# Edge gathers of a four-layer graph network: one tile in 96 brought in row by row by the sync engine, with slots granted earlier

## The chip, the cores and the metric

One core of one Trainium2 chip. The metric is the device time of one execution in microseconds, lower is better.

## The reference

Four graph layers run one after another on 6250 nodes of 128 features. Each takes a row of features for every edge's source and sums weighted rows into the edge's destination. There are 206,250 edges, sorted by destination; 206,250 = 1611 tiles of 128 and one part of a tile.

```python
def reference(x, src, dst, edge_type_32, edge_weight, edge_weight1, ...):
    # layer 0: three attention terms, messages are a three-layer perceptron of h[src]
    # layer 1: softmax over edges of leaky_relu(a_src[src] + a_dst[dst]), sums h[src] * weight
    # layer 2: agg = segment_sum(h[src] * norm, etype * n_nodes + dst), then a weight per relation
    # layer 3: xw[src] * norm, segment_sum over dst, batch norm, relu
    x = _layernorm(x + _L0_gnn_ref(x, src, dst, ...), axis=-1)
    x = _layernorm(x + _L1_gnn_ref(x, edge_index, ...), axis=-1)
    x = _layernorm(x + _L2_gnn_ref(x, src, dst, edge_type_32, edge_weight1, ...), axis=-1)
    x = _layernorm(x + _L3_gnn_ref(x, edge_index, edge_weight, ...), axis=-1)
    return x
```

## The kernel before

A setup (build_tiles_and_tables) lays out the edges in TILES = 1612 tiles of 128 edges and makes tables that say for each pair of a tile and a block of nodes which window of the accumulator and which slot of the ring it uses. Then four edge stages follow, each with a finishing stage over the nodes behind it: attention_edges, softmax_edges, relation_edges and convolution_edges.

In an edge stage the five engines run side by side and are held together by semaphores:

- POOL (GpSimd) runs gather_rows: one indirect DMA a tile, which brings the 128 rows of features of the tile's sources from a table in DRAM into a slot of `rows`. A slot is one of RING = 32, four tiles are a group (GRP = 4), so the ring holds 8 groups of the 403. Before group g it waits for `slot_free`, g - 7 grants, from the ninth group on.
- SP (the sync engine) runs pace_gathers, one round for each group g, written out without a loop. It waits until the consumers are done with group g - 8 (the count `used`, compared with a number from the table free_all, of which it loads eight at a time into registers), grants the slots (`slot_free`), then waits until group g - 1 has landed (`gathered`) and hands it on (`rows_ready`). `used` is `summed`, counted by PE, in three stages and `taken`, counted by ACT, in relation_edges.
- The consumers work in some 502 groups of four pairs a stage, more than the 403 groups of tiles, since a tile can belong to two blocks. ACT copies terms (L1019 and L1497) or rows (L1901) out of the ring after waiting for `rows_ready`; in the last stage PE waits for it itself (L2246). DVE makes the one-hot matrices and weights, PE multiplies them with the rows (L1071, L1548, L1953, L2246), DVE adds the products up in `acc` (L915). ACT also loads a few rows of tables for each group by DMA (L935, L1864), at addresses from a register.
- The tables of slots and windows are loaded into registers of the engines that use them (L814, L838).

The core of SP's round:

```python
        if RING_GROUPS <= g < GATHERS:
            at = g - RING_GROUPS
            if at % 8 == 0:
                sp.load(regs, sh.free_all[0:1, at:at + 8])
            sp.wait_ge(used, regs[at % 8])
            sp.sem_inc(slot_free, 1)
        if g > 0:
            sp.wait_ge(sh.gathered[(g - 1) % RING_GROUPS], gathered_count(layer, g - 1))
            sp.sem_inc(rows_ready, 1)
```

Of the kernel before, what the change touches and what calls it, by code (L numbers as in the profile page):

```python
# [24 lines left out]
I32 = mybir.dt.int32  # L25
# [7 lines left out]
P = 128  # L33
N = 6250
# [10 lines left out]
RING = RING_GROUPS * GRP  # L45
HALF = WIN // 2
# [17 lines left out]
TROW = 136  # L64

# [137 lines left out]
SCRATCH = 19632  # L203


def build_tiles_and_tables(nc, sh, w, packed, win_dram, slot_dram, need_dram, block_dram):
# [5 lines left out]
    with ExitStack() as ctx:  # L212
# [46 lines left out]
        last_i, last_f = carve("scratch", [ROWS, 1], I32), carve("scratch", [ROWS, 1])  # L259
# [20 lines left out]
        need_i = carve("acc", [CHUNKS, P // GRP], I32)  # L280
        free_i = carve("acc", [1, GATHERS], I32)
        assert homes["scratch"][1] <= SCRATCH and homes["acc"][1] <= WINDOWS * AROW
        win_i = carve("scratch", [CHUNKS, P], I32)
        assert homes["scratch"][1] <= SCRATCH
# [243 lines left out]
        def _(act):  # L528
            act.dma_start(last_i, w["dst"].rearrange("(a b) -> a b", b=ROW)[:, ROW - 1:ROW],
# [34 lines left out]
        def _(v):  # L564
# [58 lines left out]
            then(v.tensor_copy(last_f, last_i))  # L623
# [227 lines left out]
def slots_of(eng, nc, sh, name, row=None, ahead=False):  # L851
    return Table(eng, nc, f"{name}_slot", sh.slot_all if row is None else row, RING - 1, ahead)

# [13 lines left out]

def gathered_count(layer, g):


    per_layer = len(range(g % RING_GROUPS, GATHERS, RING_GROUPS))
    return (layer * per_layer + g // RING_GROUPS + 1) * 16 * GRP


def gather_rows(pool, sh, layer, table, rows, slot_free):


    for g in range(GATHERS):
# [1608 lines left out]
```

## Time and profile before

| | |
|---|---|
| median of 3 runs | 8990.32 us (8986.67 to 8994.18) |
| the profiled execution | 8991.44 us, span 8989.5 us |
| busy: PE, PE's weight loads, DVE, ACT, POOL | 56%, 45%, 52%, 21%, 70% |
| mean granted clock of TensorE | 0.605 |
| first to last gather of the four edge stages | 189 to 2228, 2454 to 4472, 4620 to 6682 and 6818 to 8836 us |

Busy time leaves out register, semaphore and DMA-issuing instructions, except POOL's indirect DMAs. "issue" as what ended an idle time means that the engine waited for nothing that the profile shows. A duration behind SPq or ACTq is that of an instruction of the engine's sequencer.

### The profile page before, as it was taken

Reading aid. Unit: us, or ns where it says so; the run is one execution under the profiler, and the core shown is the slowest. Engines: PE = TensorE matmul, PEld = TensorE weight load, DVE = VectorE, ACT = ScalarE, POOL = GpSimd, SP = SyncE. Lnnn points to the kernel's source line nnn. Section 1 sums busy time; section 2 is a strip of 40 time slices with the busy share of each in tenths; the row PEclk is TensorE's granted clock in tenths of the full one; section 3 lists DMA queues with packets and bytes.
Section 4 is the critical chain, followed back from the end, with each engine's and each line's share of the span. In section 5 each row is a group of like instructions: output and inputs, shape, how many; then the busy total and the mean of one; then the engine's idle time right before and its main releaser. Section 6 shows DMA issues by size and latency. Waiting matters only on the chain. (4 is left out here: it accounts for less than half of the span.)

```text
span 8989.5 us, 168254 instructions
## 1 busy us (share of the span) xinstructions
PE 5037.8 (56%) x27621; PEld 4088.3 (45%) x27622; DVE 4678.7 (52%) x17826; ACT 1898.6 (21%) x9775; POOL 6248.5 (70%) x6530
## 2 busy tenths in 40 slices
PE   4665666565755555555526666666664444444443
PEld 3554555454644444444425656565653222222222
DVE  5555555555455555555555555555554444444445
ACT  1222222222122222222144444444430000000000
POOL 2777777776177777777637777777755777777772
PEclk7555555555755555555558888888886555555555
DMA  4222222222122222222232222222222222222222
GB/s 124 63 63 63 63 63 63 63 63 59 55 64 64 64 64 64 64 64 64 59 81 67 68 67 68 67 67 67 67 71 64 52 53 52 53 52 52 53 53 75
DMA packets 418933, 575.71 MB, mean 64 GB/s; under 512 B 128303, under 2 KB 306929, under 8 KB 418101
## 3 DMA queue, kind: packets, MB, share of 16 engines
q0 software_dynamic: 208192, 443.77, 21.2%
q10 hardware_dynamic: 135531, 79.84, 3.0%
q1 hardware_dynamic: 75086, 50.94, 2.0%
q14 instruction: 107, 0.88, 0.0%
q8 instruction: 17, 0.28, 0.0%
HBM read 541.03 MB, written 33.08 MB: 64 GB/s over the span
## 5 line engine op out<-in xcount | busy, mean ns | idle before, releaser
L883 POOL DMA_INDIRECT rows<-table_rows,src_all x3224 | 3053.8, 947 | 994.0 <-issue 982.1
L883 POOL DMA_INDIRECT rows<-table,src_all x1612 | 1548.8, 961 | 574.1 <-issue 491.0
L883 POOL DMA_INDIRECT rows<-x,src_all x1612 | 1571.8, 975 | 491.1 <-issue 491.1
L915 DVE TENSOR_TENSOR acc<-acc,out 128x129 f32 (+2 forms) x6012 | 1687.5, 281 | 166.6 <-DVE acc L915 1.1
L2246 PE MATMUL out<-rows,S 128*32 x4008 | 923.3, 410 | 1109.9 <-SPq L902 1083.9
L2246 PEld LDWEIGHTS out<-rows,S 128*32 128x32 f32 x4008 | 565.7, 157 | 1467.5 <-issue 1341.6
L1953 PE MATMUL per_base<-S,still 128*128 128x128 f32 x4016 | 683.9, 324 | 760.5 <-issue 501.7
L1071 PE MATMUL out<-rows,S 128*128 x4008 | 1009.5, 430 | 113.5 <-DVE S L1101 69.1
L1548 PE MATMUL out<-rows,S 128*64 x4008 | 972.7, 422 | 164.0 <-DVE S L1591 105.7
L1953 PEld LDWEIGHTS per_base<-S,still 128*128 128x128 f32 x4016 | 599.8, 229 | 826.3 <-issue 675.1
L1071 PEld LDWEIGHTS out<-rows,S 128*128 128x128 f32 x4008 | 870.2, 320 | 156.5 <-issue 155.3
L1548 PEld LDWEIGHTS out<-rows,S 128*64 128x64 f32 x4008 | 777.1, 220 | 207.0 <-issue 205.5
L1901 ACT COPY still<-rows 128x128 f32 x2016 | 507.0, 298 | 1187.0 <-SPq L902 999.8
L2261 DVE TENSOR_TENSOR one_hot<-rel_all,iota 128x128 f32<-128x128 f32 (+1 forms) x502 | 145.7, 290 | 1124.4 <-PE out L2246 1107.2
L1937 PE MATMUL summed_ps<-T,w_base 128*128 128x128 f32 x4016 | 679.1, 339 | 0.8 <-ACT T L1916 0.8
L1937 PEld LDWEIGHTS summed_ps<-T,w_base 128*128 128x128 f32 x4016 | 643.4, 251 | 10.8 <-ACT T L1916 1.0
L1998 DVE TENSOR_REDUCE plain<-coef_ps 128x32 f32<-128x96 f32 x502 | 129.0, 257 | 769.1 <-PE coef_ps L1929 748.3
L1019 ACT COPY terms_of<-rows 128x9 bf16 x2012 | 270.9, 200 | 1118.8 <-SPq L902 1006.7
L2347 ACT ACTIVATE own<-y (+1 forms) x7 | 6.7, 952 | 2097.2 <-DVEq L2390 2097.2
L1497 ACT COPY terms_of<-rows 128x3 bf16 x2012 | 264.3, 196 | 863.3 <-SPq L902 760.3
L1093 DVE TENSOR_REDUCE z<-zps 128x12 f32<-128x36 f32 x502 | 97.7, 195 | 669.5 <-PE zps L1058 663.3
L1563 DVE TENSOR_REDUCE z_all<-zps 128x12 f32 (+1 forms) x502 | 85.4, 170 | 668.7 <-PE zps L1534 654.8
(313 smaller groups left out, 5688.6 us busy)
## 6 DMA issues: line engine op xcount, KB each, us to landing
rows<-table_rows,src_all POOLq DMA_INDIRECT x3224
types<-types_tiled ACTq DMA_DIRECT2D x506, 64.0 KB
l_rel_rows<-rel_tiled ACTq DMA_DIRECT2D x1010, 32.0 KB
rows<-table,src_all POOLq DMA_INDIRECT x1612
rows<-x,src_all POOLq DMA_INDIRECT x1612
x<-x_all SPq DMA_DIRECT2D x14, 448.0 KB, 2.7
table<-acc ACTq DMA_DIRECT2D x7, 476.0 KB, 3.2
table_rows<-table ACTq DMA_DIRECT2D x7, 476.0 KB, 3.2
```

Source lines behind the costliest of these rows:

```text
L883: pool.indirect_dma_start(out=rows[:, t % RING, :], out_offset=None, in_=table[:, :], in_offset=bass.IndirectOffsetOnAxis(ap=sh.src_all[:, ...
L915: ins = v.tensor_tensor(to, to, out[0:rows, m % 2, u, 0:width], ALU.add)
L1019: ins = act.copy(terms_of[:, b, u, :], flat_bf[:, bass.ds(slot * (2 * TROW) + 2 * (D + 1), 9)])
L1071: mm = pe.matmul(out[:, b, u, 0:AROW], S[:, b, u].rearrange("p k d -> p (k d)"), flat[:, bass.ds(slot * TROW, AROW)], start=True, stop=True)
L1497: ins = act.copy(terms_of[:, b, u, :], flat_bf[:, bass.ds(slot * (2 * TROW) + 2 * (D + 1), 3)])
L1548: mm = pe.matmul(out[0:2 * WIN, b, u, 0:AROW], S[:, b, u].rearrange("p k d -> p (k d)"), flat[:, bass.ds(slot * TROW, AROW)], start=True, ...
L1901: ins = act.copy(still[:, b, u, :], flat[:, bass.ds(slot * D, D)])
L1937: mm = pe.matmul(summed_ps[:, b, 0:2 * GRP * HALF], w_base[:, k, :], T[:, b, k].rearrange("p g u d -> p (g u d)"), start=k == 0, stop=k == ...
L1953: mm = pe.matmul(per_base[:, b, u, :], still[:, b, u, :], S[:, b, u].rearrange("p k d -> p (k d)"), start=True, stop=True)
L1998: on(v.tensor_reduce(plain[:], coef_ps[:].rearrange("p (s k) -> p k s", s=3), axis=AX.X, op=ALU.add), coef_mm, now).then_inc(plain_ok, 1)
L2246: mm = pe.matmul(out[0:WIN, b, u, 0:D], S[:, b, u, :], flat[:, bass.ds(slot * D, D)], start=True, stop=True)
L2261: on(v.tensor_tensor(one_hot[:, b], bcast_last(sh.rel_all[:, tiles], WIN), bcast_mid(sh.iota[:], GRP), ALU.is_equal), summed, two_ago).the ...
```

## The change

Tiles 95, 191, ... 1535 of each edge stage (the last of every 96, 16 a stage) are no longer gathered by POOL. SP brings each in with 128 DMAs of one row, at an address that it reads from the list of sources (`src`, loaded into SBUF once a stage) into registers, five or six a round over 24 rounds. They go into two slots of their own behind the ring (SLOTS = 34), and the table of slots says so: the setup computes for each tile whether it is such a tile and which of the two slots it has. `free_all` becomes a table of 4-byte words, and what SP loads of it is masked with 1023. SP's round changes its order: it first grants slots, for the group two further ahead than before (LEAD = 2), then issues its rows, and last waits for group g - 1, and for the tile brought in by rows when g - 1 is its group, and hands the group on.

```diff
+LEAD = 2
+SPAN = 24
+HELPED = TILES // (SPAN * GRP)
+SLOTS = RING + 2
...
             then(v.tensor_copy(tile_t, ps_tile))
+            then(v.tensor_scalar(turn_i, tile_t, float(DIVIDE), None, op0=ALU.mult))
+            then(v.tensor_scalar(turn_i, turn_i, 16, None, op0=ALU.arith_shift_right))
+            then(v.scalar_tensor_tensor(out=last_i, in0=turn_i, scalar=-float(SPAN * GRP), in1=tile_t,
+                                        op0=ALU.mult, op1=ALU.add))
+            then(v.tensor_scalar(last_i, last_i, float(SPAN * GRP - 1), None, op0=ALU.is_equal))
+            then(v.tensor_scalar(turn_i, turn_i, 1, None, op0=ALU.bitwise_and))
+            then(v.scalar_tensor_tensor(out=last_i, in0=turn_i, scalar=1.0, in1=last_i,
+                                        op0=ALU.add, op1=ALU.mult))
             then(v.tensor_scalar(slot_i, tile_t, RING - 1, None, op0=ALU.bitwise_and))
+            then(v.tensor_tensor(slot_i, slot_i, last_i, ALU.add))
...
+def by_row(t):
+    return t % (SPAN * GRP) == SPAN * GRP - 1
+
 def gathered_count(layer, g):
-    per_layer = len(range(g % RING_GROUPS, GATHERS, RING_GROUPS))
-    return (layer * per_layer + g // RING_GROUPS + 1) * 16 * GRP
+    tiles = [t for k in range(g % RING_GROUPS, GATHERS, RING_GROUPS) for t in range(GRP * k, GRP * k + GRP)
+             if not by_row(t)]
+    return 16 * (layer * len(tiles) + sum(t < GRP * g + GRP for t in tiles))
...
             t = GRP * g + u
-            pool.indirect_dma_start(
-                out=rows[:, t % RING, :], out_offset=None, in_=table[:, :],
-                in_offset=bass.IndirectOffsetOnAxis(ap=sh.src_all[:, t:t + 1], axis=0),
-            ).then_inc(sh.gathered[g % RING_GROUPS], 16)
+            if not by_row(t):
+                pool.indirect_dma_start(
+                    out=rows[:, t % RING, :], out_offset=None, in_=table[:, :],
+                    in_offset=bass.IndirectOffsetOnAxis(ap=sh.src_all[:, t:t + 1], axis=0),
+                ).then_inc(sh.gathered[g % RING_GROUPS], 16)
+
+class RowByRow:
+    def __init__(self, sb, sem, name, table, rows):
+        self.src = sb(f"{name}_row_src", [1, HELPED, P], I32)
+        self.listed = sem(f"{name}_row_listed")
+        self.landed = [sem(f"{name}_row_landed{k}") for k in range(2)]
+        self.name, self.table, self.rows = name, table, rows
+
+    def list_rows(self, sp, w):
+        of = w["src"][0:HELPED * SPAN * GRP * P].rearrange("(k t e) -> k t e", t=SPAN * GRP, e=P)
+        sp.dma_start(self.src[:], of[:, SPAN * GRP - 1:SPAN * GRP, :].rearrange("k t e -> t k e")
+                     ).then_inc(self.listed, 16)
+        self.regs = [sp.alloc_register(f"{self.name}_row{r}") for r in range(-(-P // SPAN))]
+        sp.wait_ge(self.listed, 16)
+
+    def fetch(self, sp, g):
+        k, part = g // SPAN, g % SPAN
+        if k >= HELPED:
+            return
+        first, end = P * part // SPAN, P * (part + 1) // SPAN
+        sp.load(self.regs[0:end - first], self.src[0:1, k, first:end])
+        for r in range(first, end):
+            node = sp.snap(self.regs[r - first], min_val=0, max_val=N - 1)
+            sp.dma_start(self.rows[r:r + 1, RING + k % 2, :],
+                         self.table[bass.ds(node, 1), :]).then_inc(self.landed[k % 2], 16)
+
+    def wait(self, sp, g):
+        if g % SPAN == SPAN - 1 and g // SPAN < HELPED:
+            k = g // SPAN
+            sp.wait_ge(self.landed[k % 2], 16 * P * (k // 2 + 1))
...
-def pace_gathers(sp, sh, layer, used, slot_free, rows_ready):
+def pace_gathers(sp, sh, layer, used, slot_free, rows_ready, helper, w):
+    helper.list_rows(sp, w)
     regs = [sp.alloc_register(f"free{layer}_{k}") for k in range(8)]
     for g in range(GATHERS + 1):
-        if RING_GROUPS <= g < GATHERS:
-            at = g - RING_GROUPS
+        at = g + LEAD - RING_GROUPS
+        if 0 <= at < GATHERS - RING_GROUPS:
             if at % 8 == 0:
                 sp.load(regs, sh.free_all[0:1, at:at + 8])
-            sp.wait_ge(used, regs[at % 8])
+            done = sp.to_reg(sp.snap(regs[at % 8]) & 1023)
+            sp.wait_ge(used, done)
             sp.sem_inc(slot_free, 1)
+        if g < GATHERS:
+            helper.fetch(sp, g)
         if g > 0:
             sp.wait_ge(sh.gathered[(g - 1) % RING_GROUPS], gathered_count(layer, g - 1))
+            helper.wait(sp, g - 1)
             sp.sem_inc(rows_ready, 1)
...
-        rows = sb("rows0", [P, RING, TROW])
+        rows = sb("rows0", [P, SLOTS, TROW])
+        helper = RowByRow(sb, sem, "l0", sh.table, rows)
```

The other three edge stages have the last two lines with rows and tables of their own.

## Rows read from the trace of the kernel before

**Rows 1.** The page, busy time of each engine.

```profile
PE 5037.8 (56%) x27621; PEld 4088.3 (45%) x27622; DVE 4678.7 (52%) x17826; ACT 1898.6 (21%) x9775; POOL 6248.5 (70%) x6530
```

**Rows 2.** Groups of instructions: line, engine, tiles, count; busy, mean ns; idle before, releaser.

```profile
L883 POOL DMA_INDIRECT rows<-table_rows,src_all x3224 | 3053.8, 947 | 994.0 <-issue 982.1 <-ACTq L2207 12.0
...
L883 POOL DMA_INDIRECT rows<-x,src_all x1612 | 1571.8, 975 | 491.1 <-issue 491.1
L883 POOL DMA_INDIRECT rows<-table,src_all x1612 | 1548.8, 961 | 574.1 <-issue 491.0 <-POOLq L159 83.1
...
L2246 PE MATMUL out<-rows,S 128*32 x4008 | 923.3, 410 | 1109.9 <-SPq L902 1083.9 <-DVE S L2264 20.0 <-issue 5.9
...
L1497 ACT COPY terms_of<-rows 128x3 bf16 x2012 | 264.3, 196 | 863.3 <-SPq L902 760.3 <-issue 92.1
```

**Rows 3.** Waits of POOL and of SP's queue: total us, times, longest.

```profile
POOL rows L883 <- issue: 1964.2, 6446, 0.3
...
SPq L902 <- DMA rows<-table_rows,src_all: 3750.5, 796, 13.9
```

**Rows 4.** Stretches of two edge stages: busy time of each engine, clock, DMA.

```profile
189.00:2228.00 2039.00, 1223.45 (x6463) 1023.05 (x6464) 1173.55 (x3976) 486.73 (x2989) 1547.90 (x1611) 0.53 0.28 63
...
2454.00:4472.00 2018.00, 1193.69 (x6466) 941.27 (x6466) 1159.48 (x4974) 411.00 (x2491) 1526.86 (x1613) 0.52 0.29 64
```

**Rows 5.** Issues of DMAs by SP and ACT: ns min/median/max, first and last start.

```profile
L355 SPq DMA_DIRECT2D win_all<-win_dram x1: 221/221/221, 99.0 to 99.0; - x1
...
L865 SPq DMA_DIRECT2D l_win_wide<-win_wide x2: 235/282/328, 188.6 to 2446.5; - x2
...
L935 ACTq DMA_DIRECT2D l_rel_rows<-rel_tiled x1010: 317/327/700, 188.6 to 4486.8; - x169
L935 ACTq FUSED_REGOPS  x992: 55/55/55, 227.0 to 4486.7; - x199
L935 ACTq MOVE l_rel_rows<-rel_tiled x992: 29/29/38, 227.1 to 4486.8; - x199
...
L1864 ACTq DMA_DIRECT2D types<-types_tiled x506: 536/549/1159, 4609.0 to 6697.2; - x169
```

**Rows 6.** Timeline where the first edge stage begins: start, us, what.

```profile
188.59 0.23 SPq L865 DMA_DIRECT2D l_win_wide<-win_wide  x1
...
188.87 0.25 SPq L865 DMA_DIRECT2D l_slot_wide<-slot_wide  x1
...
193.05 0.94 POOL L883 DMA_INDIRECT rows<-table,src_all  x1 [0.30 <-issue]
...
195.83 0.32 ACT L1019 COPY terms_of<-rows 128x9 bf16 x2 [49.37 <-SPq L902]
```

**Rows 7.** Register loads: ns min/median/max, first and last start.

```profile
L897 SPq TENSOR_LOAD <-free_all x200: 1648/1653/1863, 226.5 to 8818.0; - x100
...
L814 ACTq TENSOR_LOAD <-slot_all x126: 733/752/872, 4611.9 to 6689.3; - x126
...
L814 PEldq TENSOR_LOAD <-slot_all x126: 328/331/347, 6818.1 to 8841.9; - x126
```

**Rows 8.** Timeline of ACT and of PE in the first edge stage, after a hand-on.

```profile
1004.29 0.53 ACT L1019 COPY terms_of<-rows 128x9 bf16 x4 [1.20 <-SPq L902]
...
1005.86 2.08 PE L1071 MATMUL out<-rows,S 128*128 x8 [0.77 <-DVE S L1101]
```

**Rows 9.** Timeline of DVE in the setup.

```profile
93.29 0.28 DVE L688 TENSOR_SCALAR acc<-acc 16x128 int32<-16x128 int32 x1
93.60 0.21 DVE L689 CAST slot_t<-acc 16x128 uint8<-16x128 int32 x1
```

**Rows 10.** POOL's gathers and packets in 4650 to 6600, and gathers in 6850 to 8750.

```profile
L883 POOL DMA_INDIRECT rows<-x,src_all x1524 | 1486.1, 975 | 464.4 <-issue 464.4
...
q10 hardware_dynamic: 62436, 31.01, 5.3%
...
L883 POOL DMA_INDIRECT rows<-table_rows,src_all x1518 | 1437.8, 947 | 462.6 <-issue 462.6
```

More of the change, by code:

```diff
@@ L64 @@
 TROW = 136
+SPAN = 24
+HELPED = TILES // (SPAN * GRP)
+SLOTS = RING + 2
+DIVIDE = 2 ** 16 // (SPAN * GRP) + 1
+assert all(t * DIVIDE >> 16 == t // (SPAN * GRP) for t in range(TILES + 1)) and RING <= SPAN * GRP
 def bcast_mid(ap, n):
@@ L202 @@
 MLP_PARAMS = 15 * 16
-SCRATCH = 19632
+SCRATCH = 19376
 def build_tiles_and_tables(nc, sh, w, packed, win_dram, slot_dram, need_dram, block_dram):
@@ L280, in build_tiles_and_tables @@
         need_i = carve("acc", [CHUNKS, P // GRP], I32)
+        turn_i, last_i = carve("acc", [CHUNKS, P], I32), carve("acc", [CHUNKS, P], I32)
         free_i = carve("acc", [1, GATHERS], I32)
         assert homes["scratch"][1] <= SCRATCH and homes["acc"][1] <= WINDOWS * AROW
-        win_i = carve("scratch", [CHUNKS, P], I32)
-        assert homes["scratch"][1] <= SCRATCH
+        win_i = carve("acc", [CHUNKS, P], I32)
+        assert homes["acc"][1] <= WINDOWS * AROW
         win_t, slot_t = sb("win_t", [CHUNKS, P], U8), sb("slot_t", [CHUNKS, P], U8)
@@ L528, in _ @@
         def _(act):
-            act.dma_start(last_i, w["dst"].rearrange("(a b) -> a b", b=ROW)[:, ROW - 1:ROW],
+            act.dma_start(last_dst, w["dst"].rearrange("(a b) -> a b", b=ROW)[:, ROW - 1:ROW],
                           allow_slow_non_contiguous=True).then_inc(last_in, 16)
@@ L622, in _ @@
             v.wait_ge(const, 1)
-            then(v.tensor_copy(last_f, last_i))
+            then(v.tensor_copy(last_f, last_dst))
             v.tensor_scalar(below, thr_row, last_f[:, 0:1], None, op0=ALU.is_gt).then_inc(below_ok, 1)
@@ L851, in slots_of @@
 def slots_of(eng, nc, sh, name, row=None, ahead=False):
-    return Table(eng, nc, f"{name}_slot", sh.slot_all if row is None else row, RING - 1, ahead)
+    return Table(eng, nc, f"{name}_slot", sh.slot_all if row is None else row, SLOTS - 1, ahead)
 class WideRows:
@@ L987, in _ @@
             wide.load(sp, sh)
-            pace_gathers(sp, sh, 0, summed, slot_free, rows_ready)
+            pace_gathers(sp, sh, 0, summed, slot_free, rows_ready, helper, w)
         @block.gpsimd
@@ L1424, with softmax_edges @@
 NO_EDGE = -1.0e30
-def softmax_edges(nc, sh):
+def softmax_edges(nc, sh, w):
     with ExitStack() as ctx:
         sb, ps, sem = scope(nc, ctx)
-        rows = sb("rows1", [P, RING, TROW])
+        rows = sb("rows1", [P, SLOTS, TROW])
+        helper = RowByRow(sb, sem, "l1", sh.table1, rows)
         flat = rows[:].rearrange("p r c -> p (r c)")
@@ L1463, in _ @@
             wide.load(sp, sh)
-            pace_gathers(sp, sh, 1, summed, slot_free, rows_ready)
+            pace_gathers(sp, sh, 1, summed, slot_free, rows_ready, helper, w)
             sp.wait_ge(w_in, 16)
@@ L1834, in relation_edges @@
         sb, ps, sem = scope(nc, ctx)
-        rows, still = sb("rows2", [P, RING, D]), sb("still2", [P, 2, GRP, D])
+        rows, still = sb("rows2", [P, SLOTS, D]), sb("still2", [P, 2, GRP, D])
+        helper = RowByRow(sb, sem, "l2", sh.x2, rows)
         one_hot = sb("one_hot2", [P, GRP, HALF])
@@ L1874, in _ @@
             sp.dma_start(n_all[:], sh.n_dram).then_inc(params, 16)
-            pace_gathers(sp, sh, 2, taken, slot_free, rows_ready)
+            pace_gathers(sp, sh, 2, taken, slot_free, rows_ready, helper, w)
             sp.wait_ge(params, PARAMS)
@@ L2202, in _, with convolution_edges @@
                 chain.close()
-def convolution_edges(nc, sh):
+def convolution_edges(nc, sh, w):
     with ExitStack() as ctx:
         sb, ps, sem = scope(nc, ctx)
-        rows = sb("rows3", [P, RING, D])
+        rows = sb("rows3", [P, SLOTS, D])
+        helper = RowByRow(sb, sem, "l3", sh.table3, rows)
         flat = rows[:].rearrange("p r c -> p (r c)")
@@ L2223, in _ @@
             sp.dma_start(w_all[:], sh.w_dram).then_inc(w_in, 16)
-            pace_gathers(sp, sh, 3, summed, slot_free, rows_ready)
+            pace_gathers(sp, sh, 3, summed, slot_free, rows_ready, helper, w)
             sp.wait_ge(w_in, 16)
@@ L2454, in build @@
             zero_semaphores(nc, sh)
-            attention_edges(nc, sh)
+            attention_edges(nc, sh, w)
             zero_semaphores(nc, sh)
@@ L2460, in build @@
             zero_semaphores(nc, sh)
-            softmax_edges(nc, sh)
+            softmax_edges(nc, sh, w)
             zero_semaphores(nc, sh)
@@ L2468, in build @@
         zero_semaphores(nc, sh)
-        convolution_edges(nc, sh)
+        convolution_edges(nc, sh, w)
         zero_semaphores(nc, sh)
```

6 lines of the change are left out of this document (3 added, 3 removed).

## Prediction, made before the change was run

> **What bounds the kernel now.** I read the page first. POOL is the busiest engine, 6248.5 us of 8989.5, 70%, though not full [rows 1]. The groups of instructions say with what: L883, the indirect gathers of rows, 6448 of them. Take busy time plus idle time per gather and leave out the two waits that begin a stage. The gathers from `table` take (1548.8 + 491.0) / 1612 = 1.265 us each, those from `table_rows` (two stages) (3053.8 + 982.1) / 3224 = 1.252 us, those from `x` (1571.8 + 491.1) / 1612 = 1.280 us [rows 2]. The waits of POOL say that the gap is no wait: 6446 times "issue", never over 0.3 us [rows 3]. So a grant by SP was never late, and each gather starts as soon as POOL can issue it. The stretches of the first two edge stages last 2039 and 2018 us [rows 4], 1612 periods of 1.265 and of 1.252; all four stages by their periods make 1612 x 5.049 = 8139 of the 8989.5 us.
>
> Is another engine equally late? The consumers wait for rows: in the second and the fourth of these stages ACT at L1497 and PE at L2246 stand idle for SP's hand-on (L902) for 760 and 1084 us [rows 2]. A stage has about 503 consumer groups (2012 copies, four a group), so that is 1.5 to 2.2 us of room in each 4.0. And SP itself waits 3750.5 us in 796 waits for the gathers from `table_rows` to land, 4.71 us out of 5.01 per group of four tiles [rows 3]. SP has nearly nothing to do, POOL never rests. In the edge stages the time is the number of gathers times POOL's period.
>
> **The change, part by part.** *Removed:* by_row() takes tiles 95, 191, ... 1535 from POOL, 1612 // 96 = 16 a stage. The gain is 16 x (1.265 + 1.252 + 1.280 + 1.252) = 16 x 5.049 = 80.8 us, if nobody else becomes late.
>
> *Added on SP:* for each such tile 128 row DMAs, spread over 24 rounds: 5.33 a round, with one register load. What may a round take? POOL needs 95 periods for 24 rounds, at its fastest 95 x 1.252 / 24 = 4.95 us. The trace has no row DMA with its address in a register on one partition, so I bound it. An issue on SP that fills one partition took 221 ns (L355) and 235 to 328 (L865) [rows 5], and its successor began 0.28 us later [rows 6]. That is the lower end, 0.28 a row, as the address comes from a register here. The nearest row for the address is ACT's L935: a 55 ns register operation and a 29 ns move ahead of the issue [rows 5]. With 0.25 for the issue and three gaps of about 0.035 I get 0.44 us, the value I take. The upper end is L1864, whose issue took 549 ns [rows 5]: 0.75 with the same work ahead of it and the gaps. The load of five or six registers: loads of four registers with 4-byte words took 331 ns on PE and 752 on ACT; SP's own load of eight 2-byte elements (L897) took 1653 [rows 7]. I take 0.75, nearest in kind, ends 0.33 and 1.65. The mask, two waits and two signals are register and semaphore work like that 55 ns; I put them at 0.3 with their gaps. The grants' load once in eight rounds becomes one of 4-byte words: 0.1 a round, ends 0.05 and 0.2.
>
> Sum of a round: 5.33 x 0.44 + 0.75 + 0.3 + 0.1 = 3.5 us. Low end 5.33 x 0.28 + 0.33 + 0.3 + 0.05 = 2.2, high end 5.33 x 0.75 + 1.65 + 0.3 + 0.2 = 6.15. Against 4.95 there is 1.4 us of cover, so I cost SP's work at nothing. With 0.75 for the load, the cover is gone at (4.95 - 1.15) / 5.33 = 0.71 us a row.
>
> The Trainium skill ("DMA: Bandwidth & Descriptors", "Why a DMA increments its semaphore by 16 and not by 1", where it compares generations) puts a DmaMemcpy of earlier generations at 512 sequencer cycles. With the SyncEngine's 1.2 GHz ("Trainium Kernel Development and Optimization" of the Trainium skill, "NeuronCore Architecture") that is an estimate of 0.43 us an issue, 0.62 with the address work, and a round of 4.4 us: still under the bound, with little left. The one-partition issues above were quicker than that.
>
> *Moved:* the row issues stand between the grant and the hand-on of group g-1, so they can delay both. The hand-on: group g-1 lands a whole round after group g-2 was handed on, 5 us later, and the fetch is over after 3.5. Where two loads meet in a round with six rows it may be late by a fraction, against 1.5 to 2.2 us of room a group. The grant: SP begins round g when g-2 has landed. The first group's last gather ended about 194.0 and ACT could begin at 195.83 [rows 6], 1.8 us after, when POOL is one and a half gathers into g-1. Before, the grant for g came then, 3.2 us early. LEAD adds two rounds: 13 us early. What SP now waits for sooner is `used` of group g-6 in place of g-8. Its rows were handed on four rounds earlier, 20 us; as consumer groups straddle tiles, rows up to g-4 may be needed, handed on 10 us before. From ACT's copies after a hand-on (1004.29) to the end of the next batch of L1071 is 3.7 us (1005.86 + 2.08) [rows 8], so some 6 us are left. No consumer queues behind SP beyond that: rows_ready is its only signal to them.
>
> *Start and end of a stage:* list_rows waits for its own load before round 0. Even 5 us for it leaves the first stage's round 0 a start near 194, and two fetches later the first hand-on comes near 201 in place of 195.8. POOL has eight groups granted at the start, 40 us; SP wins back 1.4 us a round. In the last 19 rounds nothing is fetched (16 x 24 = 384), so the tail stays as it is.
>
> *Setup:* seven small vector operations on 16x128 integers. L688 and L689 started 0.31 apart [rows 9]: 2.2 us, if the setup hangs on DVE, else nothing. I count 2.2.
>
> *Traffic:* POOL's mean gather is 975 ns in the third edge stage, with the most traffic issued elsewhere (62436 packets), and 947 in the fourth with none [rows 10]. If that is the packets' doing, 4096 more a stage, should a row make two, cost 28 x 4096 / 62436 = 2 ns a gather, some 12 us over all. By issues: the second and the fourth stage together also have a mean of 947 [rows 2], though half of the 1010 issues of L935 [rows 5] are in the second; so 505 issues cost at most 1 ns, 2048 at most 4, 25 us. It may be vector work that meets the gathers, and then it is nothing. Ends 0 and 25; I take 2.
>
> Sum: 8991.4 (the profiled execution, 1.1 over the median of the runs) - 80.8 + 2.2 + 2 = 8914.8, so 8914 as a median.
>
> **Rivals.** *SP becomes the bound (slower).* For it: no row shows such an issue, and the high end of the round, 6.15 us, is over what POOL leaves. Against it: that needs the slowest issue of another shape. Before, 24 rounds took 96 x 1.262, a round 5.05. (1.262 is the mean period.) A row at 0.75 with my load of 0.75 makes 5.15 us: 0.10 x 1536 rounds = +154 us, 9145. Both high ends give +1.10 x 1536 = 1690 us, near 10680. It decides from 0.71 us a row; break-even with before is at 0.73. Chance 0.12.
>
> *No gain at all.* The row DMAs use the transfer engines that the gathers use, and what POOL doesn't start it waits for. The engines' share is 0.28 and 0.29 in these stages [rows 4], and POOL waits for landings only through SP's grants, which have 13 us; so a slower landing would have to be very slow. It would give 8991. Chance 0.05. The Trainium skill ("DMA: Bandwidth & Descriptors", "Issuing engines are not separate DMA queues") speaks for this one: starting DMAs from several engines "will only save the time on the sequencer", usually small beside the transfer. By that rule the sum would be about 8991. The trace does not agree here, since the issue is 1.25 us a tile and is what everything waits for.
>
> *Part of the gain.* SP falls behind for some rounds at each start, or wherever its loads meet, and POOL stalls 5 to 12 us a stage: 20 to 50 us given back, 8935 to 8965. Against it: 40 us of ring at the start. Chance 0.07.
>
> **How the numbers follow.** Forecast 0.76, with its own range 8900 to 8932 (traffic 0 to 25, setup 0 to 2, and some 10 us for how vector work and gathers meet, which made the means differ between stages). Part 0.07, none 0.05, SP bound 0.12. About 0.2%, 18 us, is what a measurement of this kernel can tell from no change. The first two are faster by more, 0.83; within 0.05; slower 0.12. The range 8897 to 8965 leaves out the last two cases and a little: 0.18.
>
> **What would show it.** POOL: 6384 gathers at L883's place, "issue" as before, no wait for SP's grants; each edge stage 20 us shorter. SP: 8192 row issues of about 0.25 us, loads under 0.8 us, and still about 1 us or more a round of waiting for gathers. The consumers' idle time for SP falls by about 20 us a stage. The prediction is wrong if POOL shows waits for SP, if SP's waits for landings vanish, or if the mean gather grows by more than 4 ns.

## The result, and the profile after

The changed kernel takes 8923.99 us as the median of four runs (8922.79 to 8924.39), the kernel before 8988.49 (8985.28 to 8994.18) on the same chip. The ratio is 0.9926, with a 95% interval of 0.9914 to 0.9937. The prediction was 8914 with a range of 8897 to 8965, so the time is in the range and 10 us over the point. The profiled execution took 8924.39 us, with a span of 8922.5: 67.0 us less than the span before.

The page's line of busy times, to be read against [rows 1]:

```profile
PE 5047.6 (57%) x27621; PEld 4094.2 (46%) x27622; DVE 4682.0 (52%) x17833; ACT 1897.8 (21%) x9775; POOL 6194.4 (69%) x6466
```

POOL has 64 instructions fewer, and only POOL's busy time fell by more than a microsecond. DVE has the seven new operations. The groups of POOL's gathers, busy time and mean ns, then idle time before them (the line has moved from L883 to L907):

```profile
L907 POOL DMA_INDIRECT rows<-table_rows,src_all x3192 | 3028.8, 949 | 984.9 <-issue 972.7 <-ACTq L2276 12.2
...
L907 POOL DMA_INDIRECT rows<-x,src_all x1596 | 1558.3, 976 | 486.5 <-issue 486.5
L907 POOL DMA_INDIRECT rows<-table,src_all x1596 | 1534.6, 962 | 573.4 <-issue 486.3 <-POOLq L165 87.1
```

Against [rows 2] there are 6384 gathers instead of 6448, and what ends the idle time before each is "issue" as before. The periods are 1.266, 1.254 and 1.281 us where they were 1.265, 1.252 and 1.280. The idle part of a period is the same to a tenth of a nanosecond or two (972.7 / 3192 = 0.3047, before 982.1 / 3224 = 0.3046). The gathers themselves are 1 to 2 ns longer in the mean. The waits of POOL and of SP's queue, in us, times and longest:

```profile
POOL rows L907 <- issue: 1945.5, 6382, 0.3
...
SPq L968 <- DMA rows<-table_rows,src_all: 1074.0, 766, 5.5
SPq L968 <- DMA rows<-table,src_all: 555.1, 387, 5.5
SPq L968 <- DMA rows<-x,src_all: 554.6, 379, 5.9
```

POOL never waits for a grant. SP still waits for landings, but in the two stages with `table_rows` for 1074 us and no longer for 3750.5 [rows 3]. The stretches of the four edge stages, from the first to the last gather of each:

```profile
193.00:2215.00 2022.00, 1226.42 (x6470) 1026.03 (x6470) 1177.03 (x3978) 486.74 (x2989) 1534.56 (x1596) 0.53 0.28 64
2440.00:4442.00 2002.00, 1199.38 (x6470) 946.77 (x6470) 1161.47 (x4975) 411.03 (x2491) 1515.03 (x1597) 0.51 0.28 65
4590.00:6635.00 2045.00, 1307.09 (x8451) 1230.33 (x8451) 1063.08 (x4478) 844.64 (x3980) 1558.27 (x1596) 0.81 0.26 68
6767.00:8768.00 2001.00, 915.42 (x3984) 560.92 (x3984) 831.25 (x2989) 0.00 (x0) 1513.85 (x1596) 0.54 0.20 54
```

Taken start to start of the first and last gather, the four stages last 2019.9, 2000.0, 2043.6 and 1999.5 us, 8063.1 in all. Before, it was 2038.9, 2017.1, 2061.8 and 2016.7, together 8134.5. That is 71.4 us less in the sum, between 17.1 and 19.0 a stage. TensorE's granted clock is the same in the first stage (0.53, close to the lower of its two levels, 1.2 and 2.4 GHz) and 0.01 lower in the second than in [rows 4]. The first gather of all starts 4.4 us later (193.6, before 189.2), and the finishing stages and the tail take the same time within 1 us in the sum. 71.4 - 4.4 = 67.0 us, which is the fall of the span.

What SP does in a round, by the line of each instruction (ns as minimum, median and maximum, then the first and last start):

```profile
L937 SPq TENSOR_LOAD <-l_row_src x1536: 527/1235/1463, 195.7 to 8666.3; - x192
...
L940 SPq MOVE rows<-table_rows x4096: 29/29/42, 2439.5 to 8670.0; - x196
L940 SPq DMA_DIRECT2D rows<-table_rows x4096: 224/225/428, 2439.6 to 8670.1; - x196
...
L959 SPq TENSOR_LOAD <-free_all x200: 532/702/717, 219.9 to 8739.9; - x100
```

The row issue takes 0.225 us, the load of five or six words 1.235 in the median, and the grants' load fell from 1.653 [rows 7] to 0.702 us. The loads of the row list are of three kinds, by where in the list they begin. Three rounds in a row (1000 to 1016 us) show one of each, in ns:

```profile
L937 SPq TENSOR_LOAD <-l_row_src x3: 697/1242/1439, 1002.9 to 1013.0; - x3
```

Every third load begins at a multiple of sixteen words, and its five words take 0.69 us (the median of 512 such loads in the trace). The five words of the next take 1.24, and the six of the third, which begin ten words behind such a multiple, take 1.44. The mean of all 1536 is 1.10 us. The timeline of SP in the middle of the first edge stage gives the pitch of the rows:

```profile
1003.80 1.91 SPq L940 DMA_DIRECT2D rows<-table  x5
```

Five issues from 1003.80 on take 1.91 us, so the pitch is (1.91 - 0.22) / 4 = 0.42 us. A round's work follows from the waits. SP waits 2183.7 us over all. Each stage has 19 rounds without a fetch, 76 in all, in which it waits about 4.7 us as before; that is 357 us. The other 1536 rounds share 1827 us, or 1.2 us of waiting each. A round of 5.0 us thus holds 3.8 us of work.

The timeline where the first edge stage begins:

```profile
193.63 0.94 POOL L907 DMA_INDIRECT rows<-table,src_all  x1 [87.12 <-POOLq L165]
...
196.66 5.94 SPq L940 DMA_DIRECT2D rows<-table  x10
...
202.80 0.54 ACT L1086 COPY terms_of<-rows 128x9 bf16 x4 [51.91 <-SPq L968]
```

ACT begins 9.2 us after the first gather, and before it was 6.6 (195.83 [rows 6] against 189.24): the two rounds' fetches lie ahead of the first hand-on. POOL goes on gathering through it, and nothing of it is seen later. The consumers' groups in the fourth and the second stage:

```profile
L2316 PE MATMUL out<-rows,S 128*32 x4008 | 920.9, 409 | 1095.4 <-SPq L968 1058.1 <-DVE S L2334 20.7 <-DVE acc L981 10.6
...
L1565 ACT COPY terms_of<-rows 128x3 bf16 x2012 | 264.3, 196 | 844.4 <-SPq L968 738.2 <-issue 95.0
```

Their idle time for SP's hand-on fell by 25.8 us (from 1083.9) and 22.1 us (from 760.3) against [rows 2]. In the first stage that of ACT's copies fell by 17.9 us (from 1006.7) and in the third by only 8.5 (from 999.8). The tiles come earlier, and the consumers had room for it.

### The profile page after: what moved, and what is told of

It is laid out like the page before. It is cut to its first block and busy times, and to the rows that moved or that the text cites. A ratio compares the mean times of both kernels' runs of the same rounds, so it can differ in the third digit from the quotient of the medians.

```text
span 8922.5 us, 197473 instructions
## 1 busy us (share of the span) xinstructions
PE 5047.6 (57%) x27621; PEld 4094.2 (46%) x27622; DVE 4682.0 (52%) x17833; ACT 1897.8 (21%) x9775; POOL 6194.4 (69%) x6466
## 3 DMA queue, kind: packets, MB, share of 16 engines
q1 hardware_dynamic: 91598, 55.33, 2.4%
## 5 line engine op out<-in xcount | busy, mean ns | idle before, releaser
L907 POOL DMA_INDIRECT rows<-table_rows,src_all x3192 | 3028.8, 949 | 984.9 <-issue 972.7
L907 POOL DMA_INDIRECT rows<-table,src_all x1596 | 1534.6, 962 | 573.4 <-issue 486.3
L907 POOL DMA_INDIRECT rows<-x,src_all x1596 | 1558.3, 976 | 486.5 <-issue 486.5
```

The source lines that it names most:

```text
L907: pool.indirect_dma_start(out=rows[:, t % RING, :], out_offset=None, in_=table[:, :], in_offset=bass.IndirectOffsetOnAxis(ap=sh.src_all[:, ...
```

## The experiments

Each was timed beside the kernel before on the same chip, whose time differs a little from chip to chip (8988 to 9004 us); "spans" is the sum of the four edge stages from first to last gather in the profiled execution, 8134.5 us before and 8063.1 after. Each profile shows one execution. Two of the changed kernel, one program, differ by 6.2 us in these spans, so a difference of a few microseconds between two profiles shows nothing.

**POOL gathers all tiles again, with the rest of the change kept.** SP fetches nothing. The setup does the same seven operations, and the last of them writes a tile that nothing reads.

```diff
-    return t % (SPAN * GRP) == SPAN * GRP - 1
+    return False
...
-            then(v.tensor_tensor(slot_i, slot_i, last_i, ALU.add))
+            then(v.tensor_tensor(turn_i, slot_i, last_i, ALU.add))
...
-        if g < GATHERS:
-            helper.fetch(sp, g)
...
-            helper.wait(sp, g - 1)
```

> POOL gathers all 1612 tiles of a stage again and SP brings in no row; the setup's new operations, the two slots more, the list of sources, LEAD = 2 and the new order of SP's round stay. In the changed kernel the four spans from first to last gather fell by 71.4 us and not by 80.8, and the first gather came 4.4 us later and not 2.2. Theory A (the row DMAs make POOL's gathers 1 to 2 ns longer): without them the mean gathers are those of before, 961, 947 and 975 ns, the spans are those of before, and only the setup is left: 8988.5 + 2 to 4, so 8991 to 8993. Rival B (it is the layout, the grants' lead or the order of the round): the means stay near 962, 949 and 976 and the time is 9000 to 9003.

Measured: 9002.15 us (8996.95 to 9008.73, eleven runs) against 8998.02, ratio 1.0006 (0.9997 to 1.0015). The spans sum to 8140.0 us, and the first gather starts at 191.5. The gain is gone with the 64 gathers. The earlier grants, the new order and the 4-byte table are worth nothing by themselves. The time in microseconds is the one that rival B gave, but the kernel before took 8998.02 on this chip, 9.5 us more than beside the result. The mean gathers are 962, 949 and 975 ns, and the median gather is 945 ns where it was 944 in the profile before. What the gathers have over their median, summed, is 87.0 us here and 87.5 before, so the layout and SP's order show no price. Theory A isn't confirmed either, as its means of 961 and 947 ns did not come back.

**The same, but SP issues all 8192 rows, into the two spare slots.** POOL gathers the tiles as well, so the rows are read by nobody.

```diff
-    return t % (SPAN * GRP) == SPAN * GRP - 1
+    return False
...
-            then(v.tensor_tensor(slot_i, slot_i, last_i, ALU.add))
+            then(v.tensor_tensor(turn_i, slot_i, last_i, ALU.add))
```

> As the kernel without rows, but SP issues its 8192 row DMAs all the same, into the two extra slots, whose content nobody reads; POOL still gathers all tiles. It shows the price of the row DMAs alone. Theory A: 6448 gathers of 1.0 to 1.8 ns more each, so 6 to 12 us over the kernel without rows: 8998 to 9005. Rival B (the lengthening has nothing to do with them): the same time as the kernel without rows within 3 us. Rival C (SP's queue holds up POOL): 20 us or more over it, with waits of POOL for SP.

Measured: 9005.12 us (9000.1 to 9015.61, eleven runs), ratio 1.0009 (1.0 to 1.0018), spans 8139.8, first gather at 193.9. The groups of POOL in the run without rows, then in the one with them:

```profile
L907 POOL DMA_INDIRECT rows<-table_rows,src_all x3224 | 3058.2, 949 | 994.0 <-issue 981.8 <-ACTq L2273 12.2
```

```profile
L907 POOL DMA_INDIRECT rows<-table_rows,src_all x3224 | 3058.9, 949 | 994.5 <-issue 982.3 <-ACTq L2276 12.2
```

8192 rows add 0.7 us to 3224 gathers. The traffic of the rows adds nothing in the spans and 3 us in the medians, where eleven runs of one kernel spread over 12 to 16. That is rival B, and no cost of the rows can be told from none. The first gather starts 2.4 us later, which also happens between two executions of one program (see Setup below).

**LEAD = 0**: no earlier grant, with the rows still behind the grant.

```diff
-LEAD = 2
+LEAD = 0
```

> The changed kernel with LEAD = 0: grants first in each round, but no group further ahead than before. By my account a grant then comes 3.2 us before POOL needs it, as before the change, because it stands ahead of the row issues: 8924 within 5 us, no wait of POOL for SP. Rival (the lead is what makes the change work): SP's rounds start late often enough that POOL waits, 0.1 us or more in most groups, 8960 to 9100.

Measured: 8933.04 us (8925.38 to 8936.56), ratio 0.9926 (0.9911 to 0.9941), which is the ratio of the changed kernel. Spans 8067.3. POOL's waits are again "issue" alone (1945.2 us, 6382 times, never over 0.3). The two groups of lead neither cost nor gain anything while the grant stands ahead of the rows.

**LEAD = 0, and the rows ahead of the grant**, so that each grant comes behind a fetch.

```diff
-LEAD = 2
+LEAD = 0
...
     for g in range(GATHERS + 1):
+        if g < GATHERS:
+            helper.fetch(sp, g)
         at = g + LEAD - RING_GROUPS
...
-        if g < GATHERS:
-            helper.fetch(sp, g)
```

> LEAD = 0 and the row issues ahead of the grant. The grant then comes about 3.5 us after the round begins, against 3.2 us that POOL leaves: fetches of 2.9 us fit, those of 3.4 to 4.3 us don't. My theory: POOL waits in more than half of the 384 rounds of a stage, 0.2 to 1 us each, with the waits shown at SP: 9050 to 9400, slower than before the change. Rival (the ring has room of its own, eight groups, so the place of the grant doesn't matter): 8924 within 5 us.

Measured: 9478.01 us (9476.57 to 9481.54), ratio 1.0535 (1.0519 to 1.0551), spans 8617.1. The waits of POOL:

```profile
POOL rows L907 <- issue: 1659.1, 5443, 0.3
POOL rows L907 <- SPq L964: 842.0, 939, 2.8
```

939 gathers wait for the grant. Together the two rows have 842.0 + 1659.1 - 1945.2 = 556 us more than with LEAD = 0 alone, and the spans grew by 8617.1 - 8067.3 = 550. The mechanism is as expected, and the time is above the 9400 us that I had given as its upper end. An estimate from the same rows gives the size: a round of SP begins some 1.8 us after the end of a group's last gather [rows 6], and the grant now comes 3.8 us of work later still, at 5.6 us, while POOL needs it after a group's 5.06. That is 0.5 us late for each round with a fetch; 550 us over 1536 such rounds are 0.36. I had counted with 3.5 us of work. The rows ahead of the grant were run with LEAD = 0 alone.

**SPAN = 16**: a tile of every 64, 25 a stage, eight rows a round. The list of sources lies one tile per partition, and the eight words of a load are aligned.

```diff
-SPAN = 24
+SPAN = 16
...
-DIVIDE = 2 ** 16 // (SPAN * GRP) + 1
+DIVIDE = -(-2 ** 16 // (SPAN * GRP))
...
-        self.src = sb(f"{name}_row_src", [1, HELPED, P], I32)
+        self.src = sb(f"{name}_row_src", [HELPED, P], I32)
...
-        sp.load(self.regs[0:end - first], self.src[0:1, k, first:end])
+        sp.load(self.regs[0:end - first], self.src[k:k + 1, first:end])
```

> SPAN = 16: SP brings in one tile of 64, 25 a stage, eight rows a round. In the changed kernel a row takes 0.41 us of SP (a register operation, a move, an issue of 0.22) and a load 0.70 us where its words are aligned, as they all are here. The round: 8 x 0.41 + 0.70 + 0.45 = 4.4 us, against 63 x 1.253 / 16 = 4.93 that POOL leaves. My theory: POOL stays the bound, 36 gathers less than the changed kernel, -45 us, and some 5 us for 4608 more row DMAs: 8884. Rival (SP's round is over POOL's, as it would be with 1.24 us for the load and the row DMAs slowed by their number): SP stops waiting for landings, above 8924. (The list of sources lies on one partition for each tile, as it doesn't fit otherwise.)

Measured: 8882.09 us (8876.31 to 8884.65) against 8996.84, ratio 0.9871 (0.9854 to 0.9887), spans 8019.0. That is 44.1 us below the changed kernel's, for 36 gathers fewer at 1.25. A second run beside the last experiment gave 8879.83 and a ratio of 0.9875 (0.986 to 0.989). The load, and SP's and POOL's waits:

```profile
L937 SPq TENSOR_LOAD <-l_row_src x1600: 382/699/877, 195.3 to 8704.4; - x178
```

```profile
POOL rows L907 <- issue: 1934.4, 6345, 0.3
...
SPq L968 <- DMA rows<-table_rows,src_all: 368.4, 591, 5.8
SPq L968 <- DMA rows<-table,src_all: 194.4, 308, 5.5
SPq L968 <- DMA rows<-x,src_all: 188.2, 298, 5.6
```

POOL waits for a grant once, for 0.3 us, and SP waits 751 us in all, about 0.4 us a round. The load of eight words takes 0.70 us, less than the 1.24 and 1.44 us of five or six that do not begin at a multiple of eight. SP is nearly full. The 5 us that I had allowed for 4608 more rows are not seen, as the time came out 2 us under the expected 8884.

**SPAN = 8**: sixteen rows a round, otherwise as above with `SPAN = 8`. This puts SP where the rival that SP becomes the bound has it.

```diff
-SPAN = 16
+SPAN = 8
```

> SPAN = 8: one tile of 32, 50 a stage, sixteen rows a round. Price check of the rival in which SP is the bound: 16 x 0.41 + 1.05 for a load of sixteen registers + 0.45 = 8.05 us a round, over the 4.9 that POOL leaves. My formula: 400 rounds of 8.05 us in each stage in place of some 2016 us, so 8924 + 4 x (3220 - 2016) = 13740 (13300 to 14200); SP no longer waits for landings and POOL waits for SP. Rival: the queue takes row issues slower the more there are, and the time goes beyond 15000.

Measured: 14370.33 us (two runs) against 8996.84, ratio 1.5972 (1.594 to 1.6004). The stages last 3369.9, 3356.7, 3395.8 and 3363.8 us, or 8.4 us for each of their 400 rounds. The waits and the load:

```profile
POOL rows L907 <- SPq L962: 5972.4, 1560, 15.8
```

```profile
L937 SPq TENSOR_LOAD <-l_row_src x1600: 972/1158/1233, 192.9 to 14196.1; - x178
```

POOL waits for grants in nearly every group, and SP's waits for landings, 751 us with SPAN = 16, are down to 25 us. The time is 400 rounds of SP's work a stage. I had the round at 8.05 us, about 0.4 short, and so the time at 13740; the measured one is above the 14200 that I gave as upper end. The time isn't beyond 15000, where the rival of a slowing queue has it, and the row issues keep their pitch of 0.42 us.

**The changed kernel again, unaltered**, to see how far one profile of it stands for all.

> The changed kernel once more, unaltered, on the chip of the next two runs: ratio to the kernel before 0.992 to 0.993. Its spans from first to last gather sum to about 8063 to 8068 us, 72 less than with all gathers; 64 gathers at the bare 1.249 us would be 80. Question: are those 8 us there again? Theory A (they belong to the change): the gathers of the four stages together lie about 90 us over 944 or 945 ns each, against 82 in the three kernels in which POOL gathers every tile. Rival B (chance of one profile): 82 to 84.

Measured: 8932.74 us (8921.31 to 8947.45) against 9004.42, ratio 0.9925 (0.9912 to 0.9939), spans 8056.9, 6.2 us less than in the first profile. POOL's group:

```profile
L907 POOL DMA_INDIRECT rows<-table_rows,src_all x3192 | 3028.9, 949 | 984.9 <-issue 972.7 <-ACTq L2276 12.2
```

The gathers from `table_rows` are the same to 0.1 us. Those from `x` took 1554.3 us in place of 1558.3, and those from `table` 1532.4 in place of 1534.6. Over the median of 944 ns all gathers together have 89 us, where theory A has 90. It decides less than I had thought: the three kernels in which POOL gathers every tile have 86 to 88 us over theirs and not the 82 of the expectation, and the first profile of this one program has 95.

**The gap alone.** POOL leaves the 64 tiles out and nobody brings them in. POOL zeroes the two spare slots ahead of each stage, and in the third it waits for `rel_ok` before that. The sums lack the edges of those tiles.

```diff
-def gather_rows(pool, sh, layer, table, rows, slot_free):
+def gather_rows(pool, sh, layer, table, rows, slot_free, helper):
+
+    pool.memset(rows[:, RING:SLOTS, :], 0.0).then_inc(helper.landed[0], 1)
...
         sp.wait_ge(self.listed, 16)
+        sp.wait_ge(self.landed[0], 1)
...
-        if g < GATHERS:
-            helper.fetch(sp, g)
...
-            helper.wait(sp, g - 1)
```

> POOL leaves out the same 64 tiles, but nobody brings them in: the two slots beside the ring are zeroed once a stage (a POOL memset, below 1 us), and the sums lack those tiles' edges. SP lists the sources and keeps LEAD and order, and issues no row. Theory A (the missing gather itself, a group of three in 24, shifts how vector work meets the gathers): spans sum to 8063 to 8068, the time is that of the changed kernel within 3 us. Rival B (the issues of SP, or hand-ons that they delay, lengthen the gathers): 8 us less than the changed kernel, 0.9910 to 0.9918 of the kernel before, with the full 80 us between it and the kernel without rows.

Measured: 8932.04 us (8928.16 to 8936.1) against 9004.42, ratio 0.9918 (0.9905 to 0.9932), spans 8064.0. The gathers from `table_rows`, in ns as minimum, median and maximum:

```profile
L909 POOL DMA_INDIRECT rows<-table_rows,src_all x3192: 943/947/1190, 2441.9 to 8774.2; - x200
```

The time is that of the changed kernel, whose second run beside it took 8932.74, as theory A has it. It does not settle the last microseconds, since the median gather here is 947 ns and in the changed kernel 944. 3 ns over 6384 gathers are 19 us, as much as the difference that was to be explained. What is left over the median gather, summed over the stages, is 77 us here, 95 and 89 in the two profiles of the changed kernel and 93 with LEAD = 0, and 88, 87 and 86 in three with all gathers on POOL. The 77 go with the median of 947 and not with the missing rows: the next kernel has rows from two queues, the same median, and 79 us over it. With the second experiment this says that the rows cost less than executions of one kernel differ by, and no more.

**SPAN = 16, and in the last edge stage ACT brings in tiles 31, 95, ... by rows too.** The trace shows ACT without any work there (0.00 in the stretch from 6767 above). The tiles go into two more slots, in the other three stages too, where POOL still gathers them.

```diff
+HALFWAY = 31
-SLOTS = RING + 2
+SLOTS = RING + 4
...
+def by_pool(layer, t):
+    return not by_row(t) and not (layer == 3 and halfway(t))
...
+        for k in range(HELPED):
+            if k >= 2:
+                act.wait_ge(slot_free, SPAN * (k - 2) + HALFWAY // GRP + 1)
+            for part in range(P // 16):
+                act.load(regs, self.src[k:k + 1, 16 * part:16 * part + 16])
+                for r in range(16):
+                    node = act.snap(regs[r], min_val=0, max_val=N - 1)
+                    at = 16 * part + r
+                    act.dma_start(self.rows[at:at + 1, RING + 2 + k % 2, :],
+                                  self.table[bass.ds(node, 1), :]).then_inc(self.landed[k % 2], 16)
```

> SPAN = 16, and in the last edge stage ACT, which has nothing to do there, brings in another tile of 64 (tiles 31, 95, ...) the same way, into two more slots beside the ring: 128 x 0.43 + 8 x 1.1 = 64 us of ACT's queue for each tile, against some 78 us between two of them. In that stage POOL issues 50 gathers less. My theory: 25 x 1.25 = 31 us less than the kernel with SPAN = 16 alone, that is ratio 0.983 to 0.985 to the kernel before, and about 8850 where that one has 8882; no wait of POOL for SP. Rival (two queues with row DMAs hold each other up, or the first tile, asked for at once and there only after 64 us, stalls the ring): the last stage no shorter than with SPAN = 16, 8880 or more.

Measured: 8879.74 us (8863.89 to 8883.46) against 9004.42, ratio 0.9862 (0.9847 to 0.9877); the last stage takes 1971.2 us where SPAN = 16 alone has 1987.2. 25 tiles at 1.25 should have given 31 us, and the stage gave 16. The ratio is above the 0.983 to 0.985 that I expected, at the 8880 of the rival, though the stage did get shorter. The profiled execution, 8863.89 us, is the fastest of the four. The timelines of ACT and of POOL at its start, and SP's wait in the stage:

```profile
6737.85 61.27 ACTq L988 DMA_DIRECT2D rows<-table_rows  x128
```

```profile
6800.56 0.94 POOL L925 DMA_INDIRECT rows<-table_rows,src_all  x1 [11.32 <-SPq L1009]
```

```profile
SPq L1017 <- DMA rows<-table_rows: 20.0, 1, 20.0
```

ACT needs 61 us for its first tile, and group 7, which holds tile 31, is due after 40. SP waits 20 us for it with the next grants behind it, POOL uses up the slots that it has and stands still for 11.3 us. Those 11.3 are the larger part of the 15 that were missing; this profile also has a median gather of 947 ns, 3 ns over 944 on 1560 gathers, 5 us.

**The same from tile 95 on.** POOL gathers tile 31, and ACT has its first tile, 95, due only after another 16 groups. The edit is against the version before it.

```diff
-    return not by_row(t) and not (layer == 3 and halfway(t))
+    return not by_row(t) and not (layer == 3 and halfway(t) and t > HALFWAY)
...
-        for k in range(HELPED):
+        for k in range(1, HELPED):
...
-        if g % SPAN == HALFWAY // GRP and g // SPAN < HELPED:
+        if g % SPAN == HALFWAY // GRP and 0 < g // SPAN < HELPED:
             k = g // SPAN
-            sp.wait_ge(self.landed[k % 2], 16 * P * (k // 2 + 1))
+            sp.wait_ge(self.landed[k % 2], 16 * P * ((k + 1) // 2))
```

> As the kernel in which ACT helps in the last edge stage, but from its second tile on; POOL gathers tile 31 itself. With the first one POOL waited 11.3 us for a grant, since SP held group 7 back until ACT's 128 rows had landed (20.0 us of waiting for them). ACT now has tile 95 ready, asked for at the stage's start, long before group 23. My theory: no wait of POOL for SP, the last stage 24 x 1.25 = 30 us shorter than with SPAN = 16 alone, ratio 0.9835 to 0.986 to the kernel before. Rival (the 11 us were a sign of queues that hold each other up all along): the last stage at most 21 us shorter, as with the first tile.

> SPAN = 16 alone once more, for the comparison on the same chip: ratio 0.986 to 0.988 to the kernel before, 24 to 36 us over the kernel with ACT's help.

Measured: 8855.94 us (8844.07 to 8859.02) against 8990.21, ratio 0.9844 (0.983 to 0.9857); SPAN = 16 without ACT, on the same chip, 8879.83. The stretches of the last edge stage, first with ACT's tiles and then without:

```profile
6738.00:8698.00 1960.00, 912.88 (x3984) 559.87 (x3984) 832.83 (x2989) 0.00 (x0) 1482.79 (x1563) 0.54 0.21 55
```

```profile
6732.00:8720.00 1988.00, 917.11 (x3984) 561.17 (x3984) 831.19 (x2988) 0.00 (x0) 1503.73 (x1587) 0.54 0.21 54
```

POOL has 24 gathers fewer, and the stage is 28.5 us shorter from first to last gather (1958.7 and 1987.2), where 24 x 1.25 = 30 were expected. In the medians it is 23.9 us, at the low end of the 24 to 36 expected. POOL's longest wait for a grant is 0.3 us. This is the fastest version measured, 134 us under the kernel before.

## Why the prediction was right, step by step

**What bounds the kernel.** Right. The edge stages take the number of gathers times POOL's period. 64 gathers fewer, 100 fewer, and 24 more off the last stage each shortened the stages by 1.1 to 1.2 us a gather, of a period of 1.25 to 1.28, and with the gathers given back to POOL the gain was gone.

**The term of 80.8 us** was the one mis-sized: 71.4 us in the first profile of the changed kernel and 77.6 in the second. The shortfall is in the durations of the gathers, since their gaps have not changed. It is 1 to 2 ns a gather, and it lies in the long ones: 487 gathers of the first profile took over 1 us (473 in the second), 424 before. The price of traffic, 2 in my sum with ends at 0 and 25, is not shown as its cause: the rows alone added nothing to the spans. The 28 ns a gather from which that price was worked out are vector work's. From the third edge stage of the changed kernel:

```profile
5006.37 0.94 POOL L907 DMA_INDIRECT rows<-x,src_all  x1 [0.30 <-issue]
...
5007.62 1.21 POOL L907 DMA_INDIRECT rows<-x,src_all  x1 [0.30 <-issue]
5007.93 0.28 DVE L2038 TENSOR_SCALAR type_hot<-types,rel_id 128x128 bf16<-128x128 f32 x1
```

Before the change, 489 of the 1612 gathers of that stage overlap this operation of DVE (L1969 there) and take 1046 ns in the mean; the other 1123 take 944, the median. Of the 173 gathers over 1 us, 172 overlap it. After, it is 489 at 1050 and 1107 at 944, and again 172 of 173. The prediction had said that the difference may be vector work, "and then it is nothing", and that is how it came out. Which of DVE's operations around L2038 does it was not separated. One part of the 9.4 us is how executions of one kernel differ (8063.1 and 8056.9), and the cause of the last 3 us or so stays open: in the second and the fourth stage more gathers go over 1 us than before (81 and 60 in place of 54 and 31), and nothing shows why.

**SP's round at 3.5 us.** The work measures 3.8 us of 5.0, and 1.2 us of waiting are left where I had a cover of 1.4. By terms: the row 0.42 to 0.43 us in place of 0.44, the issue 0.225 in place of 0.25, the load of the row list 1.10 in the mean in place of 0.75 (1.24 in the median, and so outside "under 0.8"), the grants' load 0.70, 0.09 a round. The 0.35 us that the load had too little, less the 0.1 that the rows had too much, is the difference of the rounds, and it lay within the cover. The price took no account of where a load begins: at 0.69 us, as for every third load, the 0.75 would have held. The Trainium skill ("DMA: Bandwidth & Descriptors", "Why a DMA increments its semaphore by 16 and not by 1") has 512 cycles for a DmaMemcpy of earlier generations. At the 1.2 GHz that the prediction takes from the skill, that is an estimate of 0.43 us an issue. The trace does not agree, as this one-row issue took 0.225 us.

**The order in the round.** Right that both the grant and the hand-on stay in time, and the order is enough for it. With the grant ahead of the rows, LEAD = 0 gives the same ratio. With the rows ahead of it and no lead, 939 grants are late and the kernel is 5% slower. The rows ahead of the grant with LEAD = 2 were not run. By the numbers above, two groups of lead, 10 us, are more than the 3.8 us of work, an estimate that the lead alone would do as well. `used`, now waited for sooner, had its margin, as POOL has no wait for SP.

**Start and end of a stage.** The first hand-on came 9.2 us after the first gather, later by 2.6 than before; I had it about 5 later. Nothing stalled. The ring's 40 us cover this, but not everything: ACT's first tile, 20 us late, cost 11.3.

**Setup.** The seven operations add 2.1 us, as estimated: the cast of `slot_t` starts 2.39 us behind the first of them (94.28 and 96.67), where it started 0.31 us behind L688 [rows 9]. The first gather came 4.4 us later and not 2.2. About 1.0 us of the rest is there before the seven operations begin: the first operation behind the cast of `tile_t` started at 93.29 before and at 94.28 after. The fetches are not needed for it, as the kernel that fetches nothing and leaves the tiles out has its first gather at 194.3. Two profiles of one program, SPAN = 16, have it at 193.7 and 191.6, so the 2.2 us are no more than executions differ by. With one profile of the kernel before, whether the change has a part in them stays open.

**The sum** is then -71.4 + 4.4 = -67.0 against -80.8 + 2.2 + 2 = -76.6: 9.4 us from the gathers and 2.2 from the start, less the 2 allowed for traffic, make 9.6 of the 10 us to the point, and the rest is rounding. Two profiles of one kernel differ by as much as the 2.2, and by most of the 9.4.

**The rivals.** SP as the bound is real, but at SPAN = 8, where a round is 8.4 us of work. At SPAN = 24 there is a cover of 1.2 us, and at 16 still 0.4. "No gain at all" fell with the gain itself, and the run of rows into spare slots shows no time that the row transfers take from the gathers. The Trainium skill ("DMA: Bandwidth & Descriptors", "Issuing engines are not separate DMA queues") says that issuing from more engines saves only the time on the sequencer. That is exactly what is saved here, and the trace does not agree that it is small: POOL's issue of a tile, 1.25 us with its gap, is what the whole stage waits for. "Part of the gain" by a stall was not seen in the changed kernel, and it was seen in the first version with ACT.

## What to carry to other kernels

When one engine issues all transfers and the trace shows "issue" and never a wait between them, each transfer moved to an idle queue is worth nearly its whole period (1.1 to 1.2 us of 1.25 to 1.28 here), even if the other queue needs forty times as long for it (128 rows at 0.42 us, 54 us, against 1.25), as long as its work per round stays under the bounding engine's. Work out that budget from the queue's own waiting time, and put the signals that others wait for ahead of the long work in the round: without a lead, the order was worth 550 us here, and with the right order the lead was worth nothing. Let the queue's register loads begin at aligned words: five words took 0.69 or 1.24 us by that alone. Look at the first item of a stage by itself, because it has no earlier round to be prepared in.

## What the runs showed of the hardware

- A DMA of one row to one partition, with its source address from a register, is issued by SP in 0.220 to 0.225 us (medians for the three tables) and by ACT in 0.219, with a pitch of 0.42 us on SP. Each row makes two packets: the hardware queue has 91598 with the 8192 rows and 75214 in the kernel that lists the sources and fetches none, 16384 less.
- A load of registers on SP took 1.65 us for eight 2-byte elements [rows 7] and 0.70 for eight 4-byte words that begin at a multiple of eight. From one partition, five words took 0.69 where they began at a multiple of sixteen and 1.24 where they began five words behind it, and six words ten behind it took 1.44. Sixteen that began at a multiple of sixteen took 1.16. More words can be cheaper than fewer, and where the load begins decides.
- The median gather of 128 rows was 944, 945 or 947 ns, the same in all four stages of an execution and different between executions, also of kernels on one chip. 3 ns over 6384 gathers are 19 us.
- A gather is longer where it overlaps some of DVE's work: 1046 ns in the mean for the 489 that overlap L1969 in the third edge stage before the change, 944 for the other 1123. The longest took 1.46 us.
- 8192 extra row transfers beside the gathers made these no longer: 958.5 ns in the mean of all 6448 without, 958.3 with.
